# The router's softmax and top-2: two query blocks one after the other, or both in one set of vector operations

## The chip, the cores and the metric

The kernel runs on all 8 cores of one Trainium2 chip. Each core runs the same program on its own rows: two cores share one of the four batch elements, and each of them takes every second block of 256 queries. Nothing is exchanged between the cores. The metric is the device time of one execution in microseconds, that of the slowest core.

## The reference

One transformer layer on `x` of shape (4, 8192, 1024): single-head causal attention with an inner residual on `v`, then a feed-forward part with a mixture of low-rank experts. Cut to what matters, with the feed-forward part's routing in full:

```python
x = x + layernorm(attn(layernorm(x), Wq, Wk, Wv, Wfc, bfc, gamma, beta))
x = x + layernorm(ffn(layernorm(x), ...))

def ffn(x, ...):                      # E = 6 experts, rank 16, top K = 2
    base_out   = x @ base_W.T + base_b
    shared_out = (x @ shared_A.T) @ shared_B.T
    logits = x @ router_W.T + router_b                 # 6 per token
    gate = softmax(logits)
    topk_w, topk_i = top_k(gate, 2)
    sparse_w = sum(one_hot(topk_i, 6) * topk_w[..., None], axis=-2)
    sparse_w = sparse_w / (sum(sparse_w) + 1e-6)
    h = einsum('bsi,eri->bser', x, routed_A)
    routed_out = einsum('bseo,bse->bso', einsum('bser,eor->bseo', h, routed_B), sparse_w)
    return base_out + shared_out + routed_out
```

## The kernel before

The program has two parts. In the first (up to 1130 us of the profile) it normalises `x` in 24 slabs of 512 tokens and projects them to keys, values and queries, which go to DRAM. In the second it loops over 16 groups `g` of 256 queries, each of two query blocks `qb` of 128. Group `g` attends to `g + 1` key blocks of 512 keys, that is to `M = 4 (g + 1)` steps of 128 keys.

A step has two halves. `plan_st` (L1003) puts eight matmuls into one of the two score banks `psS` and has ScalarE write their exponential into a ring tile `ptb` (L1017); the bank of step `m` is used again by step `m + 2`, so TensorE needs that exponential before it goes on. On a diagonal block VectorE multiplies a mask onto it (L1022). `plan_av` (L1028), which lags two steps, multiplies `ptb` with the values into `psBig` and sums it into `psX`.

All that follows attention for a group is its epilogue, written as a generator, `epi_gen` (L743), whose `yield`s cut it into stages: layer norm, transposes, output projection, residual, layer norm, transposes, the small matmuls with `routed_A` and `shared_A`, the router logits (`lg_sb`, L840), **the router's softmax and top-2 (L845 to L899)**, an empty stage (two `yield`s in a row), the transposes of its result `wtm` (L904) into `wfm`, its expansion to 96 rows (L917), the base matmuls with the expert terms, layer norm, output. While the steps of later groups are planned, every second step calls `adv(1)`, which adds one stage of the oldest pending epilogue behind the step's own instructions. What a short loop can't carry is added in a row at the end of a group (the `while` at L1058), and after the last group `drain_epi` adds the rest with nothing beside it.

Each engine runs its own instructions in the order in which they were planned. `P.op` (L48) turns the keys in `reads` and `writes` into semaphore waits between engines. Where an operation of VectorE or ScalarE touches a key that the same engine wrote or read before, or where another engine waits for it, `P.op` sets `need_drain`, and a `drain` of the engine is issued ahead of it (L149).

The routing stage works on logits of 128 tokens by 6 experts for each of the two query blocks: `lg_sb` and `esb` have 12 columns, 6 for each block. For one `qb` it issues, in this order: row maximum (L849) and its negation (L852) on VectorE, the exponential (L855) on ScalarE, then on VectorE the sum (L858), its reciprocal (L861), the product (L864), the largest gate (L867), a mask of -1e30 at it (L870) added to the gates (L874), the second largest (L877), their sum plus 1e-6 (L880, L883) and its reciprocal (L886), then the gates not below the second largest (L889, L893), scaled and written to `wtm` (L896). All columns of `sm` that it uses have one key, `smC`, and both blocks use the same columns and the same `msk6`. So block 1 begins when block 0 has ended.

Of the kernel before, what the change touches and what calls it, by code (L numbers as in the profile page):

```python
# [6 lines left out]
F32 = mybir.dt.float32  # L7
BF16 = mybir.dt.bfloat16
AF = mybir.ActivationFunctionType
ALU = mybir.AluOpType  # L10
AX = mybir.AxisListType
# [158 lines left out]
def _plan(P, ng, n_slab_a, dump, p0_only=False):  # L170
# [6 lines left out]
    def din(name, shape, dt=F32):  # L177
# [20 lines left out]
    out = nc.dram_tensor("out", [NG, 2, 128, D], F32,  # L198
                         kind="ExternalOutput").ap()
# [15 lines left out]
    with ExitStack() as st:  # L215
        def sb(name, shape, dt):
            return st.enter_context(nc.sbuf_tensor("s_" + name, shape, dt))
# [82 lines left out]
        if TRUNC == "w":  # L300
            P.op("pool", lambda e: e.nop(),
                 waits=[("dOUT", P.cnt.get("dOUT", 0))])
            with nc.Block() as block:
# [4 lines left out]
             reads=["betT"], writes=["bt8"])  # L308

        for h in range(2):  # L310
            for i in range(NCH):
# [3 lines left out]
                     reads=["bt8", "wfc"], writes=["psX"])  # L315
            P.op("dve", lambda e, h=h: e.tensor_add(
                out=ccbf[0:1, h * 512:(h + 1) * 512], in0=psX[0:1, 0:512],
                in1=bfcrow[0:1, h * 512:(h + 1) * 512]),
# [301 lines left out]
        h96_sb = sb("h96_sb", [96, GQ], BF16)  # L620
        lg_sb = sb("lg_sb", [128, 12], F32)
        esb = sb("esb", [128, 12], F32)
        msk6 = sb("msk6", [128, 6], F32)
        wtm = sb("wtm", [128, 12], BF16)
        wfm = sb("wfm", [6, GQ], BF16)
        wh_sb = sb("wh_sb", [96, GQ], BF16)
# [116 lines left out]
        def epi_gen(g, gb, M):  # L743
# [98 lines left out]
                    reads=["psS1"], writes=["lg_sb"])  # L842

                yield
                for qb in range(2):  # L845
                    lgq = lg_sb[:, qb * 6:(qb + 1) * 6]
                    eq = esb[:, qb * 6:(qb + 1) * 6]
                    ekey = f"esb{qb}"
                    P.op("dve", lambda e, lgq=lgq: e.reduce_max(  # L849
                        out=sm[:, 16:17], in_=lgq, axis=AX.X),  # L850
                        reads=["lg_sb"], writes=["smC"])
                    P.op("dve", lambda e: e.tensor_scalar_mul(  # L852
                        out=sm[:, 17:18], in0=sm[:, 16:17], scalar1=-1.0),
                        reads=["smC"], writes=["smC"])
                    P.op("act", lambda e, lgq=lgq, eq=eq: e.activation(  # L855
                        out=eq, in_=lgq, func=AF.Exp, bias=sm[:, 17:18]),
                        reads=["lg_sb", "smC"], writes=[ekey])
                    P.op("dve", lambda e, eq=eq: e.reduce_sum(  # L858
                        out=sm[:, 18:19], in_=eq, axis=AX.X),
                        reads=[ekey], writes=["smC"])  # L860
                    P.op("dve", lambda e: e.reciprocal(  # L861
                        out=sm[:, 19:20], in_=sm[:, 18:19]),
                        reads=["smC"], writes=["smC"])
                    P.op("dve", lambda e, eq=eq: e.tensor_scalar_mul(  # L864
                        out=eq, in0=eq, scalar1=sm[:, 19:20]),
                        reads=[ekey, "smC"], writes=[ekey])
                    P.op("dve", lambda e, eq=eq: e.reduce_max(  # L867
                        out=sm[:, 20:21], in_=eq, axis=AX.X),
                        reads=[ekey], writes=["smC"])
                    P.op("dve", lambda e, eq=eq: e.tensor_scalar(  # L870
                        out=msk6[:], in0=eq, scalar1=sm[:, 20:21],
                        scalar2=-1e30, op0=ALU.is_ge, op1=ALU.mult),
                        reads=[ekey, "smC"], writes=["msk6"])
                    P.op("dve", lambda e, eq=eq: e.tensor_add(  # L874
                        out=msk6[:], in0=msk6[:], in1=eq),
                        reads=["msk6", ekey], writes=["msk6"])
                    P.op("dve", lambda e: e.reduce_max(  # L877
                        out=sm[:, 21:22], in_=msk6[:], axis=AX.X),
                        reads=["msk6"], writes=["smC"])
                    P.op("dve", lambda e: e.tensor_add(  # L880
                        out=sm[:, 22:23], in0=sm[:, 20:21], in1=sm[:, 21:22]),
                        reads=["smC"], writes=["smC"])
                    P.op("dve", lambda e: e.tensor_scalar_add(  # L883
                        out=sm[:, 22:23], in0=sm[:, 22:23], scalar1=1e-6),
                        reads=["smC"], writes=["smC"])
                    P.op("dve", lambda e: e.reciprocal(  # L886
                        out=sm[:, 23:24], in_=sm[:, 22:23]),
                        reads=["smC"], writes=["smC"])
                    P.op("dve", lambda e, eq=eq: e.tensor_scalar(  # L889
                        out=msk6[:], in0=eq, scalar1=sm[:, 21:22],  # L890
                        scalar2=None, op0=ALU.is_ge),
                        reads=[ekey, "smC"], writes=["msk6"])
                    P.op("dve", lambda e, eq=eq: e.tensor_mul(  # L893
                        out=msk6[:], in0=msk6[:], in1=eq),
                        reads=["msk6", ekey], writes=["msk6"])
                    P.op("dve", lambda e, qb=qb: e.tensor_scalar_mul(  # L896
                        out=wtm[:, qb * 6:(qb + 1) * 6], in0=msk6[:],
                        scalar1=sm[:, 23:24]),
                        reads=["msk6", "smC"], writes=["wtm"])  # L899

                yield
                yield
# [270 lines left out]
```

How the kernel before makes its waits and increments, by code:

```python
            def run(eng):  # L144
                for waits, drain, fn, inc, inc_by in self.ops[name]:
                    for s, v in waits:
                        eng.wait_ge(sems[s], v)
                    if drain:
                        eng.drain()
                    inst = fn(eng)
                    if inc is not None:
                        inst.then_inc(sems[inc], inc_by)
```

## Time and profile before

| | |
|---|---|
| median of the two runs shown | 3180.12 us (3029.89 and 3330.36) |
| the profiled execution | 3029.67 us |
| its span, slowest core | 3028.1 us |
| spans of the eight cores | 3014.9 to 3028.1 us |
| TensorE busy | 2468.1 us, 13957 matmuls |
| VectorE busy | 1160.9 us, 2515 instructions |
| ScalarE busy | 543.4 us, 1058 instructions |

The span is counted from the first to the last instruction of the slowest core, here core 2. Busy times are sums over one core. An idle time stands with the instruction behind it, together with what released that instruction. Line numbers are those of the kernel before; matmuls that are made by the helper `MM` all have line L258, so they are told apart by their tiles.

### The profile page before, as it was taken

What the parts mean: (1) busy time and instruction counts of PE and PEld (TensorE: products, weight loads), DVE (VectorE), ACT (ScalarE), POOL (GpSimd) and SP (SyncE); (2) the same over time, 40 slices, a digit from 0 to 9 for tenths busy, and PEclk for the clock granted to TensorE, in tenths of its full rate; (3) what the DMA queues carried; (4) which work ended last, traced back from release to release, by engine and by line L of the source; (5) the groups of instructions that cost most, each with busy time, mean ns of one, the idle gap of its engine ahead of it and who ended that gap; (6) DMA issues with size and microseconds to landing.
All of it is one profiled execution on the core that took longest, in us unless ns stands there. A gap on an engine that the chain in (4) does not pass through costs nothing.

```text
span 3028.1 us, 39448 instructions; the slowest of 8 cores (3014.9 to 3028.1 us)
## 1 busy us (share of the span) xinstructions
PE 2468.1 (82%) x13957; PEld 1236.7 (41%) x13957; DVE 1160.9 (38%) x2515; ACT 543.4 (18%) x1058; POOL 65.9 (2%) x110
## 2 busy tenths in 40 slices
PE   1599999999999967666767887888898889888873
PEld 0133333333333324333433544545455555555541
DVE  1254444445544424343434334332324232323333
ACT  0111111111111101211211222222222222222210
POOL 1000000000000000000000000000000000000000
PEclk9799999999999988868888899999999999999985
DMA  9543334444434242120221423525335453554600
GB/s 165 109 138 115 126 130 131 139 127 138 136 113 129 82 149 102 35 78 29 98 98 56 153 98 121 199 70 195 133 132 195 147 187 126 195 181 136 212 29 14
DMA packets 78640, 374.52 MB, mean 124 GB/s; under 512 B 9216, under 2 KB 26112, under 8 KB 45680
## 3 DMA queue, kind: packets, MB, share of 16 engines
q1 hardware_dynamic: 52352, 285.23, 25.9%
q0 software_dynamic: 26096, 86.77, 12.5%
q8 instruction: 115, 1.88, 0.2%
q14 instruction: 77, 0.63, 0.1%
HBM read 341.29 MB, written 67.11 MB: 135 GB/s over the span
## 4 chain that ended last, share of the span: by engine, by line
PE 66%; DVE 19%; issue 5%; ACT 4%; DMA 3%; DVEq 3%; ACTq 1%; POOL 0%; SPq 0%; POOLq 0%
PE psBig L258 37%; PE psS L258 26%; DVE s_xhat L487 4%; DVEq L149 2%; DVE s_xovT L733 2%; DVE s_sm L704 2%; DVE s_sm L707 2%; PE psT L728 2%; DMA s_wv<-wv 1%; DMA s_bbrow<-baseb 1%; DVE s_xov L720 1%; ACT s_sm L713 1%; PE psX L258 1%; DVE s_tscr L720 1%; ACTq L149 1%
## 5 line engine op out<-in xcount | busy, mean ns | idle before, releaser
L258 PE MATMUL psS<-s_qtile,s_ktile 128*128 128x256 bf16 x4352 | 600.3, 284 | 167.1 <-ACT s_ptb L1017 106.8
L258 PE MATMUL psBig<-s_vtile,s_ptb 128*128 128x512 bf16 x2176 | 588.3, 395 | 31.8 <-DVE s_ptb L1022 19.7
L258 PEld LDWEIGHTS psS<-s_qtile,s_ktile 128*128 128x128 bf16 x4352 | 403.6, 101 | 253.5 <-issue 194.5
L1017 ACT ACTIVATE s_ptb<-psS,s_cst 128x256 bf16<-128x256 f32 x544 | 258.0, 474 | 614.6 <-PE psS L258 599.9
L258 PE MATMUL psBig<-s_wv,s_xhat 128*128 128x512 bf16 x1536 | 364.8, 380 | 0.0
L258 PEld LDWEIGHTS psBig<-s_vtile,s_ptb 128*128 128x128 bf16 x2176 | 216.2, 101 | 194.4 <-issue 60.9
L258 PE MATMUL psBig<-s_xhat,s_wk 128*128 128x512 bf16 x1024 | 253.8, 384 | 15.0 <-DVE s_xhat L487 13.9
L555 DVE CAST s_vstg<-psBig 128x512 bf16<-128x512 f32 x192 | 132.9, 692 | 280.3 <-PE psBig L258 278.8
L720 DVE TENSOR_SCALAR s_tscr<-s_astg,s_sm 128x1024 f32<-128x1024 f32 x64 | 52.0, 813 | 411.6 <-ACT s_sm L717 411.6
L258 PEld LDWEIGHTS psBig<-s_wv,s_xhat 128*128 128x128 bf16 x1536 | 134.4, 98 | 179.5 <-issue 43.5
L517 DVE CAST s_kstg<-psBig 128x512 bf16<-128x512 f32 x192 | 132.8, 692 | 155.1 <-PE psBig L258 146.5
L258 PEld LDWEIGHTS psX<-s_onescol,s_ptb 128*128 128x128 bf16 x1088 | 109.8, 101 | 139.1 <-issue 18.5
L728 PE MATMUL psT<-s_identb,s_xov 128*128 128x128 bf16 x512 | 48.1, 250 | 142.2 <-DVE s_xov L720 142.1
L733 DVE COPY s_xovT<-psT 128x128 bf16<-128x128 bf16 x512 | 115.2, 225 | 96.4 <-PE psT L728 61.0
L258 PEld LDWEIGHTS psBig<-s_xhat,s_wk 128*128 128x128 bf16 x1024 | 90.1, 98 | 150.1 <-issue 66.3
L704 DVE BATCH_NORM_STATS2 s_sm<-s_astg 128x6 f32<-128x512 f32 x64 | 44.5, 695 | 264.8 <-ACT s_astg L949 145.8
L258 PE MATMUL psS<-s_bwt,s_xovT 128*128 128x512 bf16 x512 | 137.1, 416 | 5.1 <-DVE s_wh_sb L917 5.1
L487 DVE TENSOR_TENSOR s_xhat<-s_xs,psS 128x512 bf16<-128x512 f32 x192 | 131.9, 687 | 21.2 <-PE psS L258 4.6
L460 ACT ACTIVATE s_r_mu<-s_r_mu 1x512 f32<-1x512 f32 x24 | 15.1, 629 | 688.5 <-DVE s_r_mu L453 688.5
L258 PE MATMUL psBig<-s_xhat,s_wq 128*128 128x512 bf16 x512 | 129.5, 388 | 10.3 <-DVE s_xhat L487 9.7
L258 PE MATMUL psS<-s_wfc,s_xovT 128*128 128x512 bf16 x512 | 122.9, 383 | 0.8 <-ACT s_ptb L1017 0.8
L713 ACT ACTIVATE s_sm<-s_sm,s_cst 128x1 f32<-128x1 f32 x128 | 37.7, 294 | 445.9 <-DVE s_sm L710 443.2
(141 smaller groups left out, 1746.1 us busy)
## 6 DMA issues: line engine op xcount, KB each, us to landing
s_ktile<-kscr SPq DMA_DIRECT2D x88, 1024.0 KB, 5.6
s_vtile<-vscr SPq DMA_DIRECT2D x88, 1024.0 KB, 5.8
s_xs<-xkvC SPq DMA_DIRECT2D x16, 2048.0 KB, 11.7
s_xsbf<-xkvC POOLq DMA_DIRECT2D x16, 1024.0 KB, 12.6
kscr<-s_kstg SPq DMA_DIRECT2D x16, 1024.0 KB, 3.8
vscr<-s_vstg SPq DMA_DIRECT2D x16, 1024.0 KB, 4.2
s_xs<-xqC SPq DMA_DIRECT2D x8, 2048.0 KB, 10.7
s_x0g<-xq POOLq DMA_DIRECT2D x16, 1024.0 KB, 7.3
```

What stands on the lines that cost most here:

```text
L149: eng.drain()
L258: return lambda t: t.matmul(out=o, lhsT=l, rhs=r, start=start, stop=stop)
L487: P.op("dve", lambda e, i=i: e.tensor_mul(out=xhat[:, buf * NCH * 512 + i * 512: buf * NCH * 512 + (i + 1) * 512], in0=xs32[:, xo + i * 51 ...
L517: P.op("dve", lambda e, o=o: e.tensor_copy(out=kstg[:, o * 512:(o + 1) * 512], in_=psBig[:, (o % 4) * 512:(o % 4 + 1) * 512]), reads=[bank ...
L555: e.tensor_copy(out=vstg[:, s4 * D + h * 512: s4 * D + (h + 1) * 512], in_=psBig[:, bs:bs + 512]),
L704: P.op("dve", lambda e: e.bn_stats(out=sm[:, 0:6], in_=src_ap[:, 0:512]), reads=list(src_keys), writes=["sm_b0"])
L707: P.op("dve", lambda e: e.bn_stats(out=sm[:, 6:12], in_=src_ap[:, 512:1024]), reads=list(src_keys), writes=["sm_b1"])
L713: P.op("act", lambda e: e.activation(out=sm[:, 14:15], in_=sm[:, 13:14], func=AF.Ln, bias=cst[:, 0:1]), reads=["sm_mv", "cst"], writes=["s ...
L720: P.op("dve", lambda e: e.tensor_scalar(out=dst_ap, in0=src_ap, scalar1=sm[:, 12:13], scalar2=sm[:, 15:16], op0=ALU.subtract, op1=ALU.mult ...
L728: P.op("pe", lambda t, i=i: t.transpose(out=psT[:, i * 128:(i + 1) * 128], in_=src[:, i * 128:(i + 1) * 128], identity=identb[:]), reads=l ...
L733: P.op("dve", lambda e, i=i, qb=qb: e.tensor_copy(out=xovT[:, i * GQ + qb * 128: i * GQ + qb * 128 + 128], in_=psT[:, i * 128:(i + 1) * 128]),
L1017: P.op("act", lambda e, psSm=psSm, m=m: e.activation(out=pt_ap(m), in_=psSm[:, 0:256], func=AF.Exp, scale=SCALE, bias=cst[:, 1:2]), reads= ...
```

## The change

The routing stage does the two query blocks together wherever an operation can take 12 columns, or give two results, at once.

- The maximum, the sum and the second maximum are reduces with two results, over a view of 12 columns as 2 by 6. Negation, mask, addition, denominator and reciprocal each take both blocks.
- The two exponentials, which have a bias of their own for each block, stand next to each other on ScalarE. The final compare and multiply stay apart for each block.
- The gates are no longer normalised. The largest unnormalised exponential is 1, so the first maximum is compared with the constant 1.0, and the 1e-6 of the denominator is scaled with the softmax's sum `S`: the weight is `e / (1e-6 S + 1 + m2)`, where `m2` is the second largest `e`.
- The keys are finer: `sm_mx`, `sm_nmx`, `sm_S`, `sm_m2`, `sm_den`, `sm_rd`, `mh0`, `mh1` in place of `smC` and `msk6`.

For both blocks together, 30 operations of VectorE and 2 of ScalarE become 13 and 2. The stage stays at the same place, between the same `yield`s. The removed lines are those of the stage as it is printed above and are cut here:

```diff
-        msk6 = sb("msk6", [128, 6], F32)
+        msk12 = sb("msk12", [128, 12], F32)
...
-                for qb in range(2):
-                    lgq = lg_sb[:, qb * 6:(qb + 1) * 6]
-                    eq = esb[:, qb * 6:(qb + 1) * 6]
...
+                P.op("dve", lambda e: e.reduce_max(
+                    out=sm[:, 16:18],
+                    in_=lg_sb[:, 0:12].rearrange("p (q s) -> p q s", q=2),
+                    axis=AX.X),
+                    reads=["lg_sb"], writes=["sm_mx"])
+                P.op("dve", lambda e: e.tensor_scalar_mul(
+                    out=sm[:, 18:20], in0=sm[:, 16:18], scalar1=-1.0),
+                    reads=["sm_mx"], writes=["sm_nmx"])
+                for qb in range(2):
+                    P.op("act", lambda e, qb=qb: e.activation(
+                        out=esb[:, qb * 6:(qb + 1) * 6],
+                        in_=lg_sb[:, qb * 6:(qb + 1) * 6], func=AF.Exp,
+                        bias=sm[:, 18 + qb:19 + qb]),
+                        reads=["lg_sb", "sm_nmx"], writes=[f"esb{qb}"])
+                P.op("dve", lambda e: e.reduce_sum(
+                    out=sm[:, 20:22],
+                    in_=esb[:, 0:12].rearrange("p (q s) -> p q s", q=2),
+                    axis=AX.X),
+                    reads=["esb0", "esb1"], writes=["sm_S"])
+                P.op("dve", lambda e: e.tensor_scalar(
+                    out=msk12[:], in0=esb[:, 0:12], scalar1=1.0,
+                    scalar2=-1e30, op0=ALU.is_ge, op1=ALU.mult),
+                    reads=["esb0", "esb1"], writes=["mh0", "mh1"])
+                P.op("dve", lambda e: e.tensor_add(
+                    out=msk12[:], in0=msk12[:], in1=esb[:, 0:12]),
+                    reads=["mh0", "mh1", "esb0", "esb1"],
+                    writes=["mh0", "mh1"])
+                P.op("dve", lambda e: e.reduce_max(
+                    out=sm[:, 22:24],
+                    in_=msk12[:].rearrange("p (q s) -> p q s", q=2),
+                    axis=AX.X),
+                    reads=["mh0", "mh1"], writes=["sm_m2"])
+                P.op("dve", lambda e: e.tensor_scalar(
+                    out=sm[:, 24:26], in0=sm[:, 20:22], scalar1=1e-6,
+                    scalar2=1.0, op0=ALU.mult, op1=ALU.add),
+                    reads=["sm_S"], writes=["sm_den"])
+                P.op("dve", lambda e: e.tensor_add(
+                    out=sm[:, 24:26], in0=sm[:, 24:26], in1=sm[:, 22:24]),
+                    reads=["sm_den", "sm_m2"], writes=["sm_den"])
+                P.op("dve", lambda e: e.reciprocal(
+                    out=sm[:, 26:28], in_=sm[:, 24:26]),
+                    reads=["sm_den"], writes=["sm_rd"])
+                for qb in range(2):
+                    P.op("dve", lambda e, qb=qb: e.tensor_scalar(
+                        out=msk12[:, qb * 6:(qb + 1) * 6],
+                        in0=esb[:, qb * 6:(qb + 1) * 6],
+                        scalar1=sm[:, 22 + qb:23 + qb],
+                        scalar2=sm[:, 26 + qb:27 + qb],
+                        op0=ALU.is_ge, op1=ALU.mult),
+                        reads=[f"esb{qb}", "sm_m2", "sm_rd"],
+                        writes=[f"mh{qb}"])
+                    P.op("dve", lambda e, qb=qb: e.tensor_mul(
+                        out=wtm[:, qb * 6:(qb + 1) * 6],
+                        in0=msk12[:, qb * 6:(qb + 1) * 6],
+                        in1=esb[:, qb * 6:(qb + 1) * 6]),
+                        reads=[f"mh{qb}", f"esb{qb}"], writes=["wtm"])
```

## Rows read from the trace of the kernel before

**Rows 1.** The page: busy time of the engines, and the chain that ended last.

```profile
PE 2468.1 (82%) x13957; PEld 1236.7 (41%) x13957; DVE 1160.9 (38%) x2515; ACT 543.4 (18%) x1058; POOL 65.9 (2%) x110
...
PE 66%; DVE 19%; issue 5%; ACT 4%; DMA 3%; DVEq 3%; ACTq 1%; POOL 0%; SPq 0%; POOLq 0%
```

**Rows 2.** The cores: span and mean granted TensorE clock, slowest core.

```profile
core 2: 3028.1 us, clock 0.917
```

**Rows 3.** Waits: who waited for whom, us in total, times, longest.

```profile
PE psT L904 <- DVE s_wtm L896: 55.7, 6, 10.2
...
PE psS L258 <- ACT s_ptb L1017: 108.3, 39, 5.0
```

**Rows 4.** Timeline, open chains: start us, us, engine, line, tiles [idle before <-releaser].

```profile
1199.32 0.16 DVE L849 TENSOR_REDUCE s_sm<-s_lg_sb 128x1 f32<-128x6 f32 x1
1199.56 0.15 DVE L852 TENSOR_SCALAR s_sm<-s_sm 128x1 f32<-128x1 f32 x1
1199.85 0.30 ACT L855 ACTIVATE s_esb<-s_lg_sb,s_sm 128x6 f32<-128x6 f32 x1 [9.98 <-DVE s_sm L852]
1200.30 0.16 DVE L858 TENSOR_REDUCE s_sm<-s_esb 128x1 f32<-128x6 f32 x1 [0.59 <-ACT s_esb L855]
1200.53 0.16 DVE L861 RECIPROCAL s_sm<-s_sm 128x1 f32<-128x1 f32 x1
1200.77 0.23 DVE L864 TENSOR_SCALAR s_esb<-s_esb,s_sm 128x6 f32<-128x6 f32 x1
...
1201.33 0.23 DVE L870 TENSOR_SCALAR s_msk<-s_esb,s_sm 128x6 f32<-128x6 f32 x1
1201.64 0.17 DVE L874 TENSOR_TENSOR s_msk<-s_msk,s_esb 128x6 f32<-128x6 f32 x1
1201.88 0.16 DVE L877 TENSOR_REDUCE s_sm<-s_msk 128x1 f32<-128x6 f32 x1
...
1202.35 0.15 DVE L883 TENSOR_SCALAR s_sm<-s_sm 128x1 f32<-128x1 f32 x1
...
1207.74 0.23 DVE L896 TENSOR_SCALAR s_wtm<-s_msk,s_sm 128x6 bf16<-128x6 f32 x1
...
1208.12 0.37 PE L904 MATMUL psT<-s_identb,s_wtm 128*6 128x128 bf16 x2 [9.39 <-DVE s_wtm L896]
...
1638.91 0.37 PE L904 MATMUL psT<-s_identb,s_wtm 128*6 128x128 bf16 x2 [7.55 <-DVE s_wtm L896]
```

**Rows 5.** Timeline of covered chains, groups 10 and 14.

```profile
2355.69 1.03 PE L258 MATMUL psS<-s_qtile,s_ktile 128*128 128x256 bf16 x8
2356.04 0.30 ACT L855 ACTIVATE s_esb<-s_lg_sb,s_sm 128x6 f32<-128x6 f32 x1
...
2360.41 0.30 ACT L855 ACTIVATE s_esb<-s_lg_sb,s_sm 128x6 f32<-128x6 f32 x1 [4.07 <-DVE s_sm L852]
...
2361.41 1.03 PE L258 MATMUL psS<-s_qtile,s_ktile 128*128 128x256 bf16 x8 [2.01 <-ACT s_ptb L1017]
...
2896.86 1.03 PE L258 MATMUL psS<-s_qtile,s_ktile 128*128 128x256 bf16 x8 [1.59 <-ACT s_ptb L1017]
```

**Rows 6.** Timeline of ScalarE: two small activations in a row.

```profile
1182.00 0.29 ACT L713 ACTIVATE s_sm<-s_sm,s_cst 128x1 f32<-128x1 f32 x1 [3.53 <-DVE s_sm L710]
1182.38 0.20 ACT L717 ACTIVATE s_sm<-s_sm 128x1 f32<-128x1 f32 x1
```

**Rows 7.** Row-sum reduce, L1064: ns min/median/max, first and last start, forms.

```profile
L1064 DVE TENSOR_REDUCE s_rsum<-psX x16: 167/229/291, 1129.8 to 2917.5; 128x2 f32<-128x8 f32 x1, 128x2 f32<-128x16 f32 x1, 128x2 f32<-128x24 f32 x1, 128x2 f32<-128x32 f32 x1
```

**Rows 8.** Windows: stretch, us, busy of five engines, PEclk, DMA, GB/s; then TensorE.

```profile
1210.40:1220.40 10.00, 10.00 (x38) 3.47 (x39) 1.60 (x3) 1.79 (x3) 0.00 (x0) 0.87 0.00 0
...
2992.30:3002.30 10.00, 10.00 (x23) 2.71 (x24) 0.00 (x0) 0.60 (x1) 0.00 (x0) 0.50 0.00 0
...
1393.90:1403.90 10.00, 5.06 (x26) 2.24 (x25) 6.65 (x18) 1.47 (x5) 0.71 (x1) 0.83 0.31 107
...
1391.69 1.86 PE L258 MATMUL psS<-s_qtile,s_ktile 128*128 128x256 bf16 x8 [4.65 <-ACT s_ptb L1017]
```

More of the change, by code:

```diff
@@ L844, in epi_gen @@
                 yield
-                for qb in range(2):
-                    lgq = lg_sb[:, qb * 6:(qb + 1) * 6]
-                    eq = esb[:, qb * 6:(qb + 1) * 6]
[L848 to L899, printed above, removed]
```

## Prediction, put on record before the changed kernel was timed

> **What bounds the kernel now.** I read the page first, then the spans of the cores, then the waits, then the timeline around the routing code, then windows of the granted clock. The page says TensorE: it is busy for 82% of the span and holds 66% of the chain that ended last, VectorE 19% [rows 1]. The eight cores run the same program; the slowest, core 2, has a span of 3028.1 us, and its execution took 3029.67 us [rows 2]. That agrees with the lower of the two runs shown (3029.89); the median of 3180.12 is half way to one other run at 3330.36, so I forecast for an execution like the profiled one.
>
> The change touches one small stage, the router's softmax and top-2, which runs 16 times, once for each group of 256 queries. So what counts is TensorE's idle time at these 16 places. The waits give both kinds [rows 3]. In six of the chains TensorE stands still until VectorE has written `wtm`: 55.7 us over 6 waits. I call these the open chains; they are the first five (groups 0 to 4) and the last (15), where the loop over key blocks is too short to carry the epilogue's stages, or has ended. In the other ten, the covered chains of groups 5 to 14, attention work runs beside the chain, and no wait on `wtm` shows. There TensorE waits for an attention exponential `ptb` instead; ten of that row's 39 waits lie in these chains.
>
> **The open chain before.** [rows 4] is the chain of group 0. It starts with the first reduce at 1199.32 and its last operation starts at 1207.74 and takes 0.23: 8.65 us, in which 30 VectorE and 2 ScalarE operations run one behind the other, each on 1 to 6 elements per partition. TensorE comes back at 1208.12 after 9.39 us. First comes all of query block 0, then the same again for block 1. An operation takes 0.15 to 0.23 us, and the next starts some 0.08 later.
>
> **The covered chain before.** [rows 5], group 10: ScalarE does the exponential of block 0 at 2356.04. The one of block 1 stands next in its queue and waits for VectorE, which is still busy with block 0; it starts at 2360.41, after 4.07 us of idleness. The attention exponentials behind it can start only then, and TensorE, which needs them to reuse the score bank, stands still for 2.01 us until 2361.41. Of the ten covered chains seven have such an idle of 1.59 us (the last of them, of group 14, is shown), the others 1.94, 1.93 and 2.01: 17.0 us in all.
>
> **The change part by part.** Thirty VectorE operations become 13, since the maxima, sums, masks, denominators and reciprocals are done for both blocks at once (12 elements, or 2 results) and the normalisation by the sum goes into the denominator. The two exponentials stay, but now stand side by side. The new open chain, start to start, by the rows of the old one [rows 4]:
>
> - maximum 0.24 (1199.32 to 1199.56), negation to exponential 0.29 (to 1199.85);
> - first exponential to second: no such pair exists before. The nearest are the two small activations of the layer norm, 1182.00 to 1182.38: 0.38 [rows 6];
> - second exponential to the sum 0.45 (1199.85 to 1200.30). That makes 1.36 to here;
> - sum 0.23; compare with two constants 0.23 (the small operation with constants, L883, takes 0.15 and a gap of 0.08); add 0.24 (L874 to L877); maximum 0.23; denominator 0.23; add 0.24; reciprocal 0.24 (1200.53 to 1200.77); compare and scale 0.31 (L870 to L874); multiply 0.24; the same for block 1, 0.31, and the last multiply 0.17. That makes 2.67.
>
> In all 4.03 us against 8.65: 4.62 saved. Not shown before are a reduce to two results from 12 elements, a compare with two constants on 12 elements, and one with two scalars read from memory. For the first, the row-sum reduce takes 167 ns at its smallest, from 8 elements [rows 7], against 160 for the one in the chain, so width costs nothing to speak of. For the second the bounds are 0.23 and the 0.31 of L870. For the third: a scalar read from memory makes an operation 0.23 long instead of 0.15, so the second might cost nothing or another 0.08. I take 0.23 and no extra, as these are what the nearest forms show; the dear ends make the chain 4.27 and the saving 4.38. Upward, the five waits other than that of group 4 average (55.7 - 7.55) / 5 = 9.63, which is 0.24 more than in group 0; if the change takes that with it, it saves 4.86.
>
> Six open chains at 4.6: **27.6 us**, all on TensorE's path, because nothing else runs there. In group 4 TensorE first had attention work left and was idle for only 7.55 [rows 4], but that too has 4.6 to give. Late next in them is still `wtm`, then the two transposes and the expansion, which are not changed.
>
> In the covered chains, the exponentials no longer wait for block 0's arithmetic. The pair would end at 2356.04 + 0.38 + 0.30 = 2356.72; the next scores, begun at 2355.69, are done 1.03 later, at 2356.72 as well [rows 5]. So the attention exponential behind the pair is not late, and the idle goes whole: **17.0 us**. The wait that the change adds is that of the sum for both exponentials: VectorE stands 0.38 longer, and behind it stand the rest of the chain and, in a diagonal block, the mask multiplies that the attention matmuls need. That is hidden by the attention work that lies between the chain and the use of `wtm`, and VectorE is done some 4 us sooner. Uncovered it would cost 10 x 0.38 = 3.8 us.
>
> **The clock.** Behind an open chain TensorE begins dense work at a granted clock of 0.50 to 0.87 over the next 10 us, of levels 1.2 and 2.4 GHz; the six windows have 0.87, 0.59, 0.83, 0.83, 0.57 and 0.50, of which the first and the last are shown [rows 8]. The missing shares sum to 1.81, so at most 18.1 us are lost there. The idle stays at some 4.8 us. After such an idle elsewhere (4.65 us, ended at 1391.69) the window that begins 2.2 us later shows 0.83 [rows 8]. If all six windows were at 0.83 they would lose 10.2, and 7.9 come back; if all fell to 0.50, 30.0, and 11.9 more are lost. I take 4.0 us back, half of the first, since three of the six already stand at 0.83 or better.
>
> The Trainium skill (TensorE: Matmul & The Clock Gate, the part on the HAM clock gate) has it that half rate is the default and only activity of the array lifts it, and prices the loss at throttled time times one half. By that rule an idle that is shortened but still long brings the clock down as before; the sum without a clock term would be 2985.1 us. This trace agrees that the clock falls in idles of 4.65 us.
>
> Sum: 27.6 + 17.0 + 4.0 = 48.6. 3029.67 - 48.6 = **2981 us**, 1.6% less.
>
> **The rivals.**
>
> 1. *The clock comes back too.* With idles halved, the windows run at full clock: 27.6 + 17.0 + 18.1 = 62.7, so 2967 us, just over 2%. For it: in group 4 the idle falls to some 3 us. Against: the idles elsewhere of 4.65 us did not spare the clock.
> 2. *Only the open chains gain.* In the covered ones the exponentials still hold up `ptb`, because VectorE reaches the negated maximum late, or the exponential is not what TensorE waits for next. Then 3029.67 - 27.6 = 3002 us. For it: 29 of the 39 waits on `ptb` lie elsewhere, so it is often late without any router. Against: at 2360.41 the wait is named and is 4.07 long.
> 3. *The chain doesn't shorten.* The new forms cost more, or operations queue otherwise; without the two exponentials' 0.83 the old chain is 7.82, which 13 operations would fill at 0.60 each, where my sum has (4.03 - 0.83) / 13 = 0.25. With half the saving of the open chains and none in the covered, 3016 us. Against: every small operation of the chain lies between 0.15 and 0.23.
> 4. *Slower.* The stages shift and TensorE meets more half clock throughout: now the granted mean is 0.917 [rows 2], which is some 503 us at half rate. Each us more costs half a us of dense work. From 90 us more on it eats the 44.6; 210 us more make the kernel 2% slower, some 3090 us. Against: work and idles outside the chain stay as they are.
>
> **How the numbers follow.** Forecast 0.64, rivals 0.14, 0.12, 0.07 and 0.03, so the likeliest is 2981, with its own range of 2970 to 2990 (the clock from all 18.1 but a few us to a loss of some 5, the chain from its dear end on). The range for 8 in 10 takes in rivals 1 and 2: 2963 to 3003, leaving the third and fourth and the far ends. A difference of 2%, 60.6 us, is about what a measurement of this kernel can tell from no change; faster than that, under 2969, are rival 1 and a small part of the forecast, 0.16. Slower 0.03, within 2% the other 0.81.
>
> **What would show it.** After: 13 VectorE operations in the chain and some 4 us from first to last; TensorE's wait on `wtm` six times, some 28 us in all; in the covered chains the exponentials 0.38 apart and no TensorE idle on `ptb` behind them; granted mean clock about 0.92. Wrong it would be if chains last over 5 us, if the idle of 1.59 us appears again at another operation, or if the clock behind the open chains falls under 0.7 in all.

## The result and the profile after

| | before | changed |
|---|---|---|
| time, median of the runs beside each other | 3032.42 us | 2984.98 us |
| ratio, with its 95% interval | | 0.9838 (0.9819 to 0.9858) |
| the profiled execution | 3029.67 us | 2984.01 us |
| its span, slowest core | 3028.1 us (core 2) | 2982.5 us (core 5) |

The kernel became 1.6% faster; forecast were 2981 us, and 2% or less as the likeliest case. Timed a second time, the changed kernel took 2983.37 us, a ratio of 0.9848 (0.9829 to 0.9867). Some executions of every kernel here are lengthened by a lower clock on one die; the ratios leave these out.

The page of the changed kernel: busy time and count of each engine, and the shares of the chain that ended last.

```profile
PE 2462.3 (83%) x13957; PEld 1237.2 (41%) x13957; DVE 1113.5 (37%) x2243; ACT 542.9 (18%) x1058; POOL 65.7 (2%) x110
...
PE 68%; DVE 17%; issue 4%; DMA 4%; ACT 3%; DVEq 2%; ACTq 1%; POOL 0%; SPq 0%; POOLq 0%
```

Against [rows 1], VectorE has 272 instructions less (16 x 17) and is busy 47 us less; TensorE's work is the same, and its share of the chain that ended last grew as VectorE's fell.

The waits of the changed kernel that answer to [rows 3], with one more: who waited for whom, us in total, times, longest.

```profile
PE psT L728 <- DVE s_xov L720: 145.9, 53, 12.1
...
PE psS L258 <- ACT s_ptb L1018: 90.8, 30, 5.0
...
PE psT L905 <- DVE s_wtm L896: 27.2, 6, 5.0
```

TensorE still waits for `wtm` six times, but for 27.2 us instead of 55.7. Its waits for an attention exponential fell from 39 to 30 and from 108.3 to 90.8 us. The two together are 46.0 us less. The wait for the layer norm's output, which the change doesn't touch, is 3.8 us longer than before (142.1 there, in 53 waits).

The timeline of the open chain of group 0, to be read beside [rows 4]: start us, us, engine, line, operation, tiles.

```profile
1196.19 0.17 DVE L845 TENSOR_REDUCE s_sm<-s_lg_sb 128x2 f32<-128x12 f32 x1
1196.43 0.17 DVE L850 TENSOR_SCALAR s_sm<-s_sm 128x2 f32<-128x2 f32 x1
1196.74 0.68 ACT L854 ACTIVATE s_esb<-s_lg_sb,s_sm 128x6 f32<-128x6 f32 x2 [10.00 <-DVE s_sm L850]
1197.52 0.17 DVE L859 TENSOR_REDUCE s_sm<-s_esb 128x2 f32<-128x12 f32 x1 [0.92 <-ACT s_esb L854]
1197.60 0.16 DVE L864 TENSOR_SCALAR s_msk<-s_esb 128x12 f32<-128x12 f32 x1
1197.84 0.17 DVE L868 TENSOR_TENSOR s_msk<-s_msk,s_esb 128x12 f32<-128x12 f32 x1
1198.08 0.17 DVE L872 TENSOR_REDUCE s_sm<-s_msk 128x2 f32<-128x12 f32 x1
...
1199.05 0.29 DVE L888 TENSOR_SCALAR s_msk<-s_esb,s_sm 128x6 f32<-128x6 f32 x1
1199.41 0.17 DVE L896 TENSOR_TENSOR s_wtm<-s_msk,s_esb 128x6 bf16<-128x6 f32 x1
1199.67 0.29 DVE L888 TENSOR_SCALAR s_msk<-s_esb,s_sm 128x6 f32<-128x6 f32 x1
1200.04 0.17 DVE L896 TENSOR_TENSOR s_wtm<-s_msk,s_esb 128x6 bf16<-128x6 f32 x1
...
1200.35 0.37 PE L905 MATMUL psT<-s_identb,s_wtm 128*6 128x128 bf16 x2 [4.71 <-DVE s_wtm L896]
```

From the first reduce to the end of the last multiply it is 4.02 us, where it was 8.65. TensorE is idle 4.71 us instead of 9.39.

The timeline of the covered chain of group 10, to be read beside [rows 5].

```profile
2328.59 0.68 ACT L854 ACTIVATE s_esb<-s_lg_sb,s_sm 128x6 f32<-128x6 f32 x2
...
2328.66 1.03 PE L258 MATMUL psS<-s_qtile,s_ktile 128*128 128x256 bf16 x8
...
2330.11 0.47 ACT L1018 ACTIVATE s_ptb<-psS,s_cst 128x256 bf16<-128x256 f32 x1 [0.84 <-PE psS L258]
...
2330.44 1.03 PE L258 MATMUL psS<-s_qtile,s_ktile 128*128 128x256 bf16 x8
```

The two exponentials take 0.68 us together. The attention exponential behind them now waits for its scores and not for the router, and TensorE's next scores have no idle ahead of them. So it is in all ten covered chains.

Where the time went: from the start of the first routing chain to the end of the span core 2 took 3028.1 - 1199.3 = 1828.8 us before, and core 5 takes 2982.5 - 1196.2 = 1786.3 now, 42.5 less. The other 3.1 us of the 45.6 lie ahead of it, in the projections, which are the same. Worked out in this way for each of the eight cores, the mean fell from 1831.1 to 1786.2, by 44.9 us. TensorE's idle time in that part, summed over its gaps and averaged over the cores, fell by 42.7 us (409.5 to 366.8), its busy time by 2.2 (1421.7 to 1419.5). With the same matmuls, less busy time means a higher clock. In the profile of the second timing, worked out in the same way, the part is 48.0 us shorter than before, some 41 us of it idle time and some 7 busy time. So most of the gain is idle time, and the clock's share of it, 2 to 7 us, changes from one execution to the next.

### The profile page after: what moved, and what is told of

Read it like the earlier page. It is cut to its first block, busy times and chain, and to the rows that moved or that the text cites. A ratio compares the mean times of both kernels' runs of the same rounds, so it can differ in the third digit from the quotient of the medians.

```text
span 2982.5 us, 38886 instructions; the slowest of 8 cores (2971.2 to 2982.5 us)
## 1 busy us (share of the span) xinstructions
PE 2462.3 (83%) x13957; PEld 1237.2 (41%) x13957; DVE 1113.5 (37%) x2243; ACT 542.9 (18%) x1058; POOL 65.7 (2%) x110
## 4 chain that ended last, share of the span: by engine, by line
PE 68%; DVE 17%; issue 4%; DMA 4%; ACT 3%; DVEq 2%; ACTq 1%; POOL 0%; SPq 0%; POOLq 0%
PE psBig L258 39%; PE psS L258 27%; DVE s_xhat L487 4%; DVEq L149 2%; DVE s_sm L704 2%; DVE s_sm L707 2%; DVE s_xovT L733 2%; PE psT L728 2%; DMA s_bbrow<-baseb 1%; DMA s_wv<-wv 1%; DVE s_xov L720 1%; ACT s_sm L713 1%; DVE s_tscr L720 1%; PE psX L258 1%; DVE s_x1buf L790 1%
```

## The experiments

My theory was that the gain has two sources: shorter idles in the six open chains, and no hold-up of ScalarE in the ten covered ones. The main rival to it is that the gain goes by the count of VectorE operations, wherever they lie. A third question was the clock, where the prediction had expected 4 us.

### The exponentials together, the old arithmetic

The 30 operations of the kernel before stay; only both maxima and negations go first, into columns of their own, and the two exponentials side by side.

```diff
 for qb in range(2):
+    reduce_max -> sm[:, 24 + qb];  negate -> sm[:, 26 + qb]
+for qb in range(2):
+    exp(lg_sb[qb] + sm[:, 26 + qb]) -> esb[qb]        # reads both negations
+for qb in range(2):
     ...                       # the other 13 operations, block by block
```

> The old arithmetic, 30 VectorE operations block by block, but both maxima and negations first and the two exponentials side by side. My theory has two separate sources of the gain: the covered chains gain because the second exponential no longer waits on ScalarE ahead of the attention exponentials (17.0 us), the open chains because the chain is shorter. Here the first comes alone: no TensorE idle on ptb behind the ten covered chains; the open chains stay at 8.1 to 8.6 us (only the start of block 1's exponential, some 0.1 to 0.5 us each, is hidden). 17.0 + 6 x 0.3 = some 19 us under the kernel before, about 3013. Rival: the gain goes by the count of VectorE operations alone; then this run is like the kernel before, 3032, and the idles of 1.59 us stand where they were.

Its first timing gave 3015.44 us and no interval, so it was timed again.

> The old arithmetic with the two exponentials side by side, once more, since its first timing left one run that was not disturbed (3015.44). There TensorE's idle on ptb behind the covered chains was gone, and a new wait on wtm of 0.2 to 1.1 us stood in eight of them, because the chain of 11 us no longer fits ahead of its use. My theory: 17.0 less these 3.5 us, and 0.5 us in each of the six open chains: some 16 us under the kernel before, 3016. Rival: the count of operations alone sets the gain; then 3032.

Measured: 3016.79 us, ratio 0.9961 (0.9946 to 0.9977). The waits, and the timeline of TensorE in group 5:

```profile
PE psS L258 <- ACT s_ptb L1022: 91.4, 29, 5.0
...
PE psT L909 <- DVE s_wtm L901: 56.0, 14, 9.3
...
1750.57 0.27 PE L909 MATMUL psT<-s_identb,s_wtm 128*6 128x128 bf16 x2 [1.16 <-DVE s_wtm L901]
```

With as many operations as before, the kernel is some 12 to 14 us faster (7 to 16 by the interval), and the waits on `ptb` stand where the change has them. So count alone doesn't explain the gain; the adjacency of the exponentials is worth what the covered chains were said to be worth. But it needs the shorter chain as well: with 30 operations the chain of some 11 us isn't done when TensorE comes to its transposes, and `wtm` is now waited for 14 times instead of 6, up to 1.16 us in a covered chain. That is a wait which takes the place of the one removed, and the change avoids it only because it does both.

### The short arithmetic block by block, the exponentials apart

```diff
-    # both blocks at once: 13 operations, exponentials side by side
+    for qb in range(2):       # 11 operations and the exponential, 6 columns
+        max, negate, exp, sum, is_ge 1.0, add, max, den, add, reciprocal, is_ge * rd, mul
```

> The new arithmetic without the normalisation, but block by block and with the exponentials apart: 22 VectorE operations instead of 30. My theory: a half chain is 0.24 + 0.29 + 0.45 + nine operations of 2.19 = 3.17 us instead of 4.37, so an open chain takes 6.3 instead of 8.65 (6 x 2.35 = 14 us saved), and in the covered chains ScalarE is held 1.2 us less, so that TensorE's idle of 1.59 us falls one for one to some 0.4 (10 x 1.2 = 12 us saved). In all 26 us under the kernel before, about 3006. Rival: the covered idle comes from the exponentials being apart at all, whatever lies between; then it stays at 1.59 and the gain is 14 us, 3018.

Measured: 3005.84 us, ratio 0.9915 (0.9891 to 0.9939). The waits, and the covered chain of group 11, the kernel before (L855, and TensorE's wait behind it) ahead of this run (L857):

```profile
PE psS L258 <- ACT s_ptb L1007: 98.5, 39, 5.0
...
PE psT L894 <- DVE s_wtm L887: 41.2, 6, 7.9
...
2495.30 0.30 ACT L855 ACTIVATE s_esb<-s_lg_sb,s_sm 128x6 f32<-128x6 f32 x1 [4.07 <-DVE s_sm L852]
2496.30 1.03 PE L258 MATMUL psS<-s_qtile,s_ktile 128*128 128x256 bf16 x8 [1.59 <-ACT s_ptb L1017]
...
2482.36 0.30 ACT L857 ACTIVATE s_esb<-s_lg_sb,s_sm 128x6 f32<-128x6 f32 x1 [2.96 <-DVE s_sm L854]
2482.74 1.03 ACT L1007 ACTIVATE s_ptb<-psS,s_cst 128x256 bf16<-128x256 f32 x2
...
2483.36 1.03 PE L258 MATMUL psS<-s_qtile,s_ktile 128*128 128x256 bf16 x8 [0.49 <-ACT s_ptb L1007]
```

All 39 waits on `ptb` are there again, but shorter: ScalarE is held 2.96 us instead of 4.07, which is 1.11 less, and TensorE's idle is 0.49 instead of 1.59, which is 1.10 less. In this chain the idle follows the hold-up one for one, beyond the some 2.5 us by which ScalarE may be late (4.07 - 1.59, and 2.96 - 0.49); over all waits on `ptb` 9.8 us are gone. The rival of a fixed cost for being apart falls.

### Thirteen more operations in the chain

```diff
+                for _pad in range(13):
+                    P.op("dve", lambda e: e.tensor_scalar_mul(
+                        out=sm[:, 28:30], in0=sm[:, 26:28], scalar1=1.0),
+                        reads=["sm_rd"], writes=["sm_pad"])
                 for qb in range(2):
                     P.op("dve", ... is_ge, mult ...
```

> The changed kernel with 13 more small VectorE operations in the chain, which compute nothing that is used, each on the one before, ahead of the last four. At 0.235 us each they make it 3.05 us longer. My theory: the six open chains pay that on TensorE's path, 18 us, and the ten covered ones nothing, since wtm is used two stages later: some 18 us over the changed kernel, about 3003. Rival: VectorE's chain is on the path in the covered ones too; then 16 x 3.05 = 49 us, about 3034, and waits of TensorE on wtm appear there.

Measured: 3004.01 us, ratio 0.9908 (0.988 to 0.9937), some 19 us over the changed kernel. The waits:

```profile
PE psT L909 <- DVE s_wtm L900: 48.4, 7, 8.6
```

TensorE waits 21.2 us more for `wtm` than in the changed kernel, of which 0.56 is one new wait in a covered chain and the rest lies in the six open ones. So an operation costs about 0.25 us in an open chain and nothing in a covered one, as long as the covered chain ends ahead of its use. The rival, 3034 us, falls.

### Matmuls of no use in the idle

```diff
+                if g in (0, 1, 2, 3, 4, 15):
+                    for _j in range(20):
+                        P.op("pe", MM(psX[:, 256:512], xovT[:, 0:128],
+                                      wfc[:, 0:256], True, True),
+                             reads=["xovT0", "wfc"], writes=["psXj"])
                 yield
                 yield
```

> The changed kernel with 20 matmuls of 256 columns behind the logits in the six open chains, written to a part of a bank that nobody reads: TensorE is busy for up to 4.3 us of the 4.5 that it would be idle. The prediction's clock term was that shorter idles give some of the clock back, and none came: the windows behind the open chains have 0.80, 0.82, 0.54, 0.60, 0.56 and 0.86, in sum as before. If the idle inside the chain is what holds the clock down, it now stands at 0.9 to 1.0 in these windows and 9 to 18 us go: 2967 to 2976. Rival: the thin stages ahead (transposes, layer norms, small matmuls) hold it down, or the first dense work has to lift it anyhow; then the windows stay at 0.6 to 0.8, and the time stays at 2985, or some us above where the matmuls of no use end after wtm.

Measured: 2980.03 us, ratio 0.9826 (0.9797 to 0.9854), 3 to 5 us under the changed kernel and not to be told apart from it. The wait on `wtm`, and the windows of 10 us behind the chains of groups 0 and 2 (stretch, us, busy time of PE, PEld, DVE, ACT and POOL with counts, granted clock, DMA share, GB/s):

```profile
PE psT L911 <- DVE s_wtm L896: 11.6, 6, 2.7
...
1200.80:1210.80 10.00, 10.00 (x37) 3.26 (x38) 1.60 (x3) 1.56 (x3) 0.00 (x0) 0.83 0.00 0
...
1403.30:1413.30 10.00, 9.98 (x23) 2.72 (x24) 0.00 (x0) 0.60 (x1) 0.00 (x0) 0.50 0.00 1
```

The idle is filled in part: 11.6 of the 27.2 us of waiting are left, 2.5 to 2.7 us in each of four chains and some 0.65 in groups 1 and 4. The clock behind stays low on this core: its six windows have 0.83, 0.83, 0.50, 0.78, 0.83 and 0.85, which lose 13.8 us (10 us times the missing share), against 18.3 in the profile of the changed kernel below. Over all eight cores the six windows lose 13.9 us in the mean, where the changed kernel loses 18.1 in that profile and 18.9 in its second.

Nearly all of this difference is the window of group 4: 0.56 to 0.58 on the eight cores of the changed kernel, 0.84 to 1.00 here. The other five stand in the mean within 0.05 of where they were. Inside the chain of group 2 the clock, 0.71 to 0.76 on the cores of the changed kernel, is at its full level here, and yet the window behind it, above, has 0.50:

```profile
1396.80:1401.10 4.30, 1.70 (x16) 1.27 (x13) 2.42 (x13) 0.60 (x2) 0.00 (x0) 1.00 0.00 0
```

So neither theory holds as it was put. The matmuls lift the clock in the chain, but in five of six places not behind it. Since over 2 us of idle are left in four of the chains, a wholly filled idle isn't tested by this run.

### The logits first

The small expert matmuls (`routed_A`, `shared_A`), which stood ahead of the router logits, go behind the two exponentials, so that TensorE has them to do while VectorE works on the chain. Their copies go to ScalarE.

```diff
-  [stage] 16 expert matmuls -> psS0; VectorE: copy h96_sb, hs_sb
   [stage] 18 logit matmuls -> psS1; VectorE: copy lg_sb
   [stage] VectorE: max, negate;  ScalarE: exp, exp
+          16 expert matmuls -> psS0; ScalarE: copy h96_sb, hs_sb
           VectorE: the other 11 operations
```

> The changed kernel with the router logits ahead of the small expert matmuls (routed_A, shared_A), whose 16 matmuls of 256 columns then lie under the routing chain; their two copies out of the bank go to ScalarE, behind the exponentials. My theory: TensorE's idle of 4.5 us in an open chain is filled with 1.9 us of work at full clock or 3.7 at half, and the two copies of 0.42 us no longer stand ahead of the logits' copy: 2.7 to 4.5 us in each of five chains and less in group 4, 14 to 24 us under the changed kernel, 2961 to 2971. Rival: in the ten covered chains the copies stand ahead of the attention exponentials on ScalarE, and TensorE's idle on ptb comes back at 0.5 to 1.5 us each; then 5 to 15 us of that are lost again, 2970 to 2985.

Measured: a ratio of 0.9811 (0.9742 to 0.9881). The two executions that this rests on took 2986.23 and 2956.03 us. In the first, which was profiled, two cores came to the first routing chain 28 and 35 us later than the other six in the mean. It was timed again.

> The logits ahead of the small expert matmuls, once more: in the first timing two cores reached the first routing chain 25 us late, in the projection part, which the edit does not touch. From chain 0 to the end the eight cores took 1749 to 1772 us there, where the changed kernel has 1785 to 1788. My theory: without that accident 2942 to 2966 us. Rival: the late projection belongs to the kernel (its order of work or its place in memory); then it comes again, and the time is 2985.

Measured: 2951.22 us, ratio 0.9734 (0.9712 to 0.9756); the late projection did not come again, and the time lies in the range of the theory. The waits of this run:

```profile
PE psS L258 <- ACT s_ptb L1016: 97.2, 31, 5.4
...
PE psT L903 <- DVE s_wtm L894: 8.8, 5, 3.0
```

The wait on `wtm` is 18.4 us shorter than in the changed kernel, and the one on `ptb` is 6.4 longer. None of that stands behind the copies in the ten covered chains, where the rival had put it; group 4 has one wait there, of 0.34 us. The two sums together give 12 of some 33 us. The rest shows in the page's first row:

```profile
PE 2443.4 (83%) x13957; PEld 1229.8 (42%) x13957; DVE 1099.9 (37%) x2211; ACT 555.4 (19%) x1090; POOL 65.7 (2%) x110
```

TensorE does the same 13957 matmuls as in the changed kernel in 18.9 us less of busy time (2462.3 there), so it had more of its full clock. From the first routing chain on, in the mean over the cores, its idle time is 15.2 us less than in the changed kernel (351.6 against 366.8) and its busy time 17.2 (1402.3 against 1419.5), which makes 32.4 us. In the profile of the first timing the busy time is only 12.0 less, so this part changes from one execution to the next. The windows behind the open chains lose 10.6 us instead of 18.1, so less than half of what the clock gave came back there. This run moves more than the chain: the small matmuls themselves now lie where TensorE was idle, group 4's chain has become a covered one by the stage that is gone, and the copies no longer stand ahead of the logits' copy. Which of these lifts the clock wasn't tried alone.

### Base matmuls under the chain, alone and with the logits first

In the open chains of groups 0 to 3 and 15, the eight base matmuls of the first query block's second half go ahead of the transposes of `wtm`, into the score bank that the logits have left.

```diff
+                open_ch = g in (0, 1, 2, 3, 15)
+                if open_ch:
+                    for i in range(NCH):
+                        P.op("pe", MM(psS[1][:, 0:512], xovT[:, i * GQ: i * GQ + 128],
+                             bwt[:, i * D + 512: (i + 1) * D], i == 0, False), ...)
                 yield
                 yield
...
-                        for i in range(NCH):
+                        for i in range(0 if open_ch and bidx == 1 else NCH):
```

> The changed kernel with only the eight base matmuls of one half block ahead of the transposes of wtm, in the open chains of groups 0 to 3 and 15; the order of logits and expert matmuls stays. My theory: 1.7 us of work at full clock or 3.4 at half move into an idle of 4.5 us, 9 to 17 us in five chains, and the clock in the windows behind rises as it did with the matmuls of no use (4 us): 13 to 21 us under the changed kernel, 2964 to 2972. Rival: the work moved was cheap where it was (at full clock), and dear where it goes (at half clock), so that only the idle's worth of 1.7 us each and no clock is gained, 2976.

Measured alone: 2976.23 us, ratio 0.9815 (0.9787 to 0.9844). The theory's 2964 to 2972 is missed, and the rival's number is met. The wait on `wtm`:

```profile
PE psT L917 <- DVE s_wtm L897: 11.4, 6, 2.8
```

15.8 us of waiting for `wtm` are gone, but only some 8 us of time. In the mean over the cores TensorE's idle time is 12.4 us less than in the changed kernel and its busy time the same (1419.8 against 1419.5); the windows behind lose 16.7 us instead of 18.1. So useful work in part of the idle doesn't lift the clock over the six windows together. Single ones go both ways: in the mean of the cores group 1 falls from 0.84 to 0.57, and group 2 rises from 0.55 to 0.83. The rival's mechanism fits only in part, since it had 1.7 us of idle in each of five chains, 8.5 in all. Why the slowest core gained less than the mean isn't settled; its busy time on the page is 2467.9 us, 5.6 more than in the changed kernel.

> As the run with the logits first, and in the open chains of groups 0 to 3 and 15 the eight base matmuls of one half of the first query block go ahead of the transposes of wtm too, into the score bank that the logits have left. My theory: what is left of the idle under the chain is filled; with the expert matmuls at full clock 2.6 us are left, of which 1.7 are filled, five times 1.7 = 8 us more, 2953 to 2963. Rival: at half clock the expert matmuls take 3.7 of the 4.5 us already, the base matmuls take 3.4 and end 2.6 us behind wtm; then they only change places, and the time is that of the run before within 4 us.

> Both moves together, once more, on the chip on which each of them runs alone. If their gains add, it is the changed kernel less those of the two; 2937 was measured on another chip, 0.9705 of the kernel before. Rival: they share one idle of 4.5 us, so that the sum of the two alone exceeds what both give together.

Measured together: 2937.51 us, ratio 0.9705 (0.9689 to 0.972), and the second time 2943.53 us, 0.9721 (0.9684 to 0.9759). Both are under the 2953 to 2963 that were expected first. The wait on `wtm` of the second, and its windows behind the open chains of groups 0 and 3:

```profile
PE psT L915 <- DVE s_wtm L895: 0.5, 1, 0.5
...
1201.80:1211.80 10.00, 9.94 (x46) 3.79 (x47) 1.60 (x3) 2.59 (x5) 0.00 (x0) 1.00 0.00 0
...
1484.50:1494.50 10.00, 9.98 (x24) 2.57 (x24) 1.60 (x3) 1.19 (x2) 0.00 (x0) 0.53 0.00 0
```

The wait on the routing chain is gone but for 0.5 us. On this core five of the six windows stand at 1.00 and one at 0.53. Over all cores the windows, each from the first base matmul behind the transposes on, lose 4.8 us in the first run and 7.7 in the second, against 18.1. Alone the two moves are worth about 33 and 8 us, together 41 to 46. So the gains add, and nothing shows the shared idle of the last rival. How much the second move adds to the first is less sure: in the second timing the interval of both (0.9684 to 0.9759) holds that of the logits first alone (0.9712 to 0.9756). This version is the fastest, 2.8 to 3.0% under the kernel before and 1.2 to 1.5% under the changed one.

## Why the prediction was right, step by step

- **The open chains.** Put at 4.62 us each and 27.6 in all; the wait on `wtm` fell by 28.5 (55.7 to 27.2). The sum of single steps, 4.03 us, met the 4.02 of group 0 by luck: two of its terms were off, and cancel there. The compare with two scalars from memory takes 0.29 us instead of 0.23, near the dear end, twice in a chain. And in group 0 alone the compare with 1.0 starts 0.08 us behind the sum instead of the 0.23 that were put. The two need nothing of each other in any group; but from group 1 on the mask's keys `mh0` and `mh1` have been written by VectorE before, so that `P.op` puts a `drain` ahead of the compare, and it starts 0.24 behind, on every core:

```profile
1296.59 0.17 DVE L859 TENSOR_REDUCE s_sm<-s_esb 128x2 f32<-128x12 f32 x1 [0.97 <-ACT s_esb L854]
1296.84 0.17 DVE L864 TENSOR_SCALAR s_msk<-s_esb 128x12 f32<-128x12 f32 x1
```

  So the other five open chains take 4.21 to 4.24 us, 0.2 over the sum. They had been longer before, too (8.6 to 9.4 us), and the saving came out as forecast. Width cost next to nothing, as expected: with 12 elements or two results the operations take 0.16 to 0.17 us.
- **The covered chains.** Put at 17.0; the waits on `ptb` fell by 17.5 us, and behind the ten covered chains none is left. The experiment with the exponentials side by side, and the one with them apart, show the cause each from its side.
- **The clock.** This is the term of the sum that isn't borne out: 4.0 us were put back behind the open chains, and on the slowest core 0 came. The first three and the last of its six windows:

```profile
1202.60:1212.60 10.00, 9.99 (x35) 3.27 (x36) 1.60 (x3) 1.23 (x3) 0.00 (x0) 0.80 0.00 0
1301.90:1311.90 10.00, 9.99 (x36) 3.31 (x37) 1.60 (x3) 1.38 (x3) 0.00 (x0) 0.82 0.01 2
1405.60:1415.60 10.00, 9.98 (x24) 2.77 (x25) 0.00 (x0) 0.73 (x2) 0.00 (x0) 0.54 0.00 1
...
2951.50:2961.50 10.00, 10.00 (x38) 3.46 (x39) 1.60 (x3) 1.79 (x3) 0.00 (x0) 0.86 0.00 0
```

  With 0.59 and 0.56 in between they lose 18.3 us, and before they lost 18.1 [rows 8], in other places: groups 1 and 15 gained, groups 2 and 3 lost. Over the eight cores the mean went from 19.8 to 18.1, and to 18.9 in the second profile. What failed is the step that took the share behind a single other idle of 4.65 us for what would follow. By the rule that the prediction cited from the Trainium skill (TensorE: Matmul & The Clock Gate, the part on the HAM clock gate), a shortened but still long idle brings the clock down as before. The trace agrees in so far as the windows behind idles of up to 5.0 us show 0.54 to 0.86. But these shares don't go by the idle alone. The ten microseconds ahead of the chains of groups 1 and 4, in the changed kernel:

```profile
1285.20:1295.20 10.00, 5.57 (x42) 3.91 (x42) 3.62 (x12) 0.14 (x1) 0.00 (x0) 0.50 0.01 2
1600.50:1610.50 10.00, 9.53 (x87) 6.59 (x86) 2.17 (x7) 1.89 (x4) 0.00 (x0) 1.00 0.00 0
```

  In group 1 the clock is at its lower level well before the chain, its idle is 4.96 us, and the window behind has 0.82. In group 4 the clock is at its full level, the idle is 2.79 us, and the window has 0.56; it falls only behind the chain. What decides how much of a window is lost stays open. The sum without a clock term, 2985.1 us, is what was measured; that it fits so closely is luck in part, as the last point shows.
- **The rivals.** The clock didn't come back (first rival). Not only the open chains gained (second). The chain did shorten (third). Nothing became slower: the granted mean of the slowest core was 0.917 and is 0.921 (fourth). Of the signs of being wrong, no open chain lasts over 5 us and no idle of 1.59 us came back. The third, a clock under 0.7 behind the open chains, tells nothing if it is meant as their mean: that was 0.70 before and is 0.70 after.
- **Not foreseen:** the wait for the layer norm's output rose by 3.8 us, and the projection part happened to be 3.1 us shorter (on eight cores of one execution its length differs by 13 us and more). The two nearly cancel in the span.

## What to carry to other kernels

A chain of tiny dependent operations costs by its count and by the place where it lies, and hardly by its width: price it apart for the places where other work covers it and for those where none does. Where an engine works through its queue in order, put its small dependent operations next to each other, so that none waits ahead of work that others need; and look whether the chain, made no shorter, then misses its next use. When such an idle can't be shortened further, move independent work under it, as the reordered versions did.

## What the runs showed of the hardware that I had not expected

- The clock behind a wait isn't settled by that wait. The same program on eight cores in one execution had granted shares from 0.55 to 0.86 in the window behind the first open chain, while behind groups 2, 3 and 4 the cores agreed within 0.03 (0.54 to 0.56, 0.60, and 0.56 to 0.58). Filling the idle in part with matmuls of no use gave a quarter of the loss back, nearly all of it in one group; moving the thin work ahead of it under the chain, together with the base matmuls, gave 10 to 13 of those 18 us back. Moving the base matmuls alone gave one.
- Two VectorE operations of which neither needs the other's result started 0.08 us apart where no `drain` stood between them (once, in group 0) and 0.24 apart with one (in the fifteen other groups). So here it was the `drain` that cost 0.16 us; whether operations that do need each other's result could start closer isn't shown.
- A second scalar read from memory made a compare on 6 elements 0.06 us longer (291 ns on average, against 231 for L870 before).
